# Four-layer graph network on one core: the last layer's division and clipping as eight ScalarE activations in place of one VectorE operation

## The edit

In the last layer (`ATT3`) the VectorE operation that computes `max(num, 0) * rden` over 128 x 512 elements is taken out. ScalarE computes the same numbers as `Relu(rden * num)`, one activation of 128 x 64 for each of the eight tiles, with the tile's column of `rden` as scale. They stand in ScalarE's list behind the exponents `ex` of the next item and ahead of the fourth `below` of that item. The waits move with them; the semaphore `att_done` is now counted up by ScalarE for this layer. The first and the third layer keep VectorE's operation.

```diff
@@ block.vector
             def att_F(f, par):
                 if not f:
                     return
-                if f[0] != MEAN:
+                if f[0] in (ATT0, CHAN):
                     r = spread(rden[:, :, 0], D) if f[0] in ATT else rden[:]
                     dve.wait_ge(S["rden_done"], avg_item(*f))
                     dve.wait_ge(S["filled_done"], avg_item(*f))
...
-                    if f[0] == ATT3:
-                        v.scalar_tensor_tensor(out=dx[:, par], in0=num[:, par, :, 0:D], scalar=0.0, in1=r,
-                                               op0=ALU.max, op1=ALU.mult).then_inc(S["att_done"], 1)
@@ block.scalar
+            def att_F(f, par):
+                if f and f[0] == ATT3:
+                    act.wait_ge(S["rden_done"], avg_item(*f))
+                    act.wait_ge(S["filled_done"], avg_item(*f))
+                    act.wait_ge(S["x_done"], 16 * (item(*f) - 2))
+                    for t in range(T):
+                        last = s.activation(dx[:, par, t], num[:, par, t, 0:D], ACT.Relu, scale=rden[:, t, 0:1])
+                    last.then_inc(S["att_done"], 1)
@@ step of block.scalar
                 below_B(b, other, 2, 3)
                 elu_F(f)
                 ex_B(b, other)
+                att_F(f, other)
                 below_B(b, other, 3, 4)
                 evac_M(m, half, 1)
```

## The computation

```python
h = jnp.maximum(_layernorm(x), 0.0)
h = jnp.einsum('bnf,of->bno', h, W)
e_i, e_j = h @ a[:64, 0], h @ a[64:, 0]
e = leaky_relu(e_i[:, :, None] + e_j[:, None, :], 0.2)
e = where(adj > 0, e, MASK_VAL)
attention = softmax(e, axis=2)
x = x + relu(einsum('bij,bjo->bio', attention, h))
```

## Where the time went without the edit

| | |
|---|---|
| time, median of 3 runs | 528.7 us (526.22 to 528.86) |
| the profiled execution: its own time, its span | 529.05 us, 527.2 us |
| PE, busy | 456.0 us (86%) |
| DVE, busy | 442.2 us (84%) |
| ACT, busy | 340.8 us (65%) |
| POOL, busy | 112.8 us (21%) |

### Profiler output for the unedited kernel

The page is one execution under the profiler, slowest core; times in us unless marked ns, Lnnn a source line. Parts: engine busy times, 40 slices in busy tenths (PEclk is TensorE's granted clock), DMA queues, the critical chain, the costliest instruction groups (busy, mean ns, idle before and its releaser), DMA issues.

```text
span 527.2 us, 21839 instructions
## 1 busy us (share of the span) xinstructions
PE 456.0 (86%) x9940; PEld 427.4 (81%) x9940; DVE 442.2 (84%) x837; ACT 340.8 (65%) x739; POOL 112.8 (21%) x95
## 2 busy tenths in 40 slices
PE   1669999999989987785886998989989799999995
PEld 1458889988889886784786998989979689988895
DVE  3698999999986687887679888889699989999882
ACT  1564889888883654465555566753777578787851
POOL 2201112122122255543321111111101202222000
PEclk9967999999998998999699798999999899999999
DMA  7600010011122222341101111101101111110112
GB/s 247 249 11 2 4 22 11 16 22 24 23 44 43 44 42 43 54 71 22 21 2 21 21 23 21 22 2 22 22 1 24 23 42 42 44 25 22 43 44 62
DMA packets 10364, 20.37 MB, mean 39 GB/s; under 512 B 2720, under 2 KB 2720, under 8 KB 9760
## 3 DMA queue, kind: packets, MB, share of 16 engines
q0 software_dynamic: 5616, 10.23, 11.3%
q1 hardware_dynamic: 3600, 4.52, 2.5%
q10 hardware_dynamic: 1056, 4.23, 2.1%
HBM read 6.65 MB, written 2.10 MB: 17 GB/s over the span
## 4 chain that ended last, share of the span: by engine, by line
DVE 35%; PE 33%; ACT 17%; issue 6%; POOL 1%; ACTq 0%; DVEq 0%; POOLq 0%
PE acc L1045 9%; PE acc L1048 8%; PE acc L1053 7%; ACT below L829 6%; PE pj L983 5%; DVE hits L440 4%; DVE hits L448 4%; DVE rden L534 4%; DVE rest L485 3%; DVE low L493 3%; ACT h L795 2%; PE tp L967 1%; DVE var L362 1%; DVE cent L355 1%; DVE lnsum L347 1%
## 5 line engine op out<-in xcount | busy, mean ns | idle before, releaser
L1045 PE MATMUL acc<-top,hits 128*128 128x65 bf16 x1024 | 193.4, 195 | 14.5 <-DVE hits L448 14.5
L1045 PE MATMUL acc<-rest,hits 128*128 128x65 bf16 x1024 | 193.2, 196 | 0.0
L1048 PE MATMUL acc<-low,hits 128*128 128x65 bf16 x1024 | 193.2, 194 | 0.0
L1048 PE MATMUL acc<-rest,hits 128*128 128x65 bf16 x1024 | 193.1, 195 | 0.0
L1048 PE MATMUL acc<-top,hits 128*128 128x65 bf16 x1024 | 193.0, 194 | 0.0
L1045 PE MATMUL acc<-low,hits 128*128 128x65 bf16 x1024 | 192.9, 194 | 0.0
L1053 PE MATMUL acc<-top,maskT 128*128 128x64 bf16 (+1 forms) x1024 | 145.7, 212 | 5.3 <-DVE low L493 5.3
L1053 PE MATMUL acc<-rest,maskT 128*128 128x64 bf16 (+1 forms) x1024 | 145.4, 212 | 0.0
L1053 PE MATMUL acc<-low,maskT 128*128 128x64 bf16 (+1 forms) x1024 | 145.2, 210 | 0.0
L829 ACT ACTIVATE below<-s1bc,hp 128x1024 int8<-128x1024 f32 x128 | 142.3, 1140 | 0.3 <-DVE smx L395 0.2
L1045 PEld LDWEIGHTS acc<-top,hits 128*128 128x128 fp8e4 x1024 | 101.3, 99 | 26.7 <-DVE hits L448 16.3
(11 more groups left out here) (142 smaller groups left out, 937.4 us busy)
## 6 DMA issues: line engine op xcount, KB each, us to landing
x<-dx POOLq DMA_DIRECT2D x31, 256.0 KB, 3.3
hits<-in_adj ACTq DMA_DIRECT2D x4, 1024.0 KB, 8.7
x<-betas POOLq DMA_DIRECT2D x8, 256.0 KB, 3.3
out_x<-x SPq DMA_DIRECT2D x8, 256.0 KB, 2.6
x<-in_x SPq DMA_DIRECT2D x1, 1536.0 KB, 14.8
x<-in_x SPq DMA_DIRECT2D x2, 256.0 KB, 2.9
betas<-in_L_gnn_ln_beta SPq DMA_DIRECT2D x1, 256.0 KB, 25.4
acol<-in_L_gnn_a ACTq DMA_DIRECT2D x4, 0.2 KB, 2.5
```

The costliest lines, as they stand in the source:

```text
L1045: mm(acc[:, c, o:o + V], C[:, par, j, rowt], cuts[s_][:, j, 0:V], start=(j == 0 and s_ == 0), stop=False)
L1048: last = mm(acc[:, c, o + V:o + VQ], miss[:, par, j, rowt], cuts[s_][:, j, V:VQ], start=False, stop=(j == T - 1 and s_ == 2))
```

## On the chip

The edit cost 1.1% of the run time.

The changed kernel takes 529.75 us (median of 20 runs, 528.13 to 535.88), the kernel before 525.67 us (median of 20 runs, 523.12 to 529.19). The ratio on record is 1.0106, with a 95% interval of 1.0077 to 1.0134, which is 5.6 us slower, and 4.0 to 7.0 by the interval. The two medians are 4.1 us apart and the two means 4.8.

A forecast was written before the change was run, and what follows sets the result against it. The prediction took a chain through projection, hp, below, hits and TensorE's next item to bound the last layer's steps. Losses of 0.1 + 3.3 + 0.3 + 1.3 = 5.0 us gave 533.7 us, range 530.8 to 536.3.

The forecast's parts named there:

- What VectorE saves is worth nothing in the regular step: Last layer, steady step: VectorE's 0.67 us saved buys next to nothing, as its first hits need ScalarE's two below anyway.
- The strongest case for a faster kernel: VectorE, busy some 13 of 14 us, sets the pace; seven removals of 0.67 us against 1.3 give 525.3 us; faster: 0.02.
- The size of the eight activations: ScalarE's added work per item: 2.02 us as in layer three, counted as 1.9 since the next one overlaps the last.
- The loss per regular step: Four steps after the first: 1.9 us of activations less about 1.07 of slack before hp, 0.83 each, together 3.3 us.
- A later hT: Projection's input in the last layer: hT comes later and may hold up the projection, but inside the same delay.
- The first step: First of the five last-layer steps: 1.8 us of slack before hp against 1.9 us of activations, a loss of 0.1 us.
- The step of the last item's masks: Step without a next item to project: VectorE's time saved and the later below nearly cancel, 0.3 us as an estimate.
- The end: Dx feeds the addition to x without overlap: 0.69 us becomes 2.02 plus a crossing of about 0.06, 1.3 us more.

## Afterwards

### Why the forecast of about 1% slower was right, and which terms were off

The words used here: a step is the time from one copy of the projection (`hp`, ScalarE) to the next, about 16 us in the last layer; `ex` are the exponents, `below` the sign masks that ScalarE writes, `hits` the masks that VectorE makes of them and TensorE's matmuls read, `num` ScalarE's copies of TensorE's results. Of the last layer's steps, four are regular and alike, one ahead of them still holds work of the third layer (the first step), and the step that makes the masks of the last item has no next item to project.

The main cause of the loss is the place of the eight activations: they stand between ex and hp in ScalarE's list and take 1.9 us, where ScalarE had 1.0 to 1.1 us to spare, its wait for TensorE's projection ahead of hp. In the changed kernel this wait is gone. The pace is then set by a loop of ScalarE and VectorE alone (hp, below, hits, cent, sq, below, hits, pre, ex, the activations, hp), and TensorE waits 0.5 to 0.6 us for its input hT in four steps, a wait that it did not have before. Four regular steps took 66.80 us instead of 63.87: a loss of 2.93 us, the largest part of the whole.

That it is a threshold and not the amount of work is shown by two runs. With four of the eight tiles on ScalarE at the same place, 0.95 us of work, the four steps took 63.87 us, as before, and ScalarE's wait before hp shrank from 1.10 to 0.15 us. With all eight activations a step later, behind num, where ScalarE waits 1.34 us anyway, they took 64.37 us.

- **What VectorE saves is worth nothing in the regular step.** Forecast, and shown: with VectorE's 128x512 operation left out and nothing given to ScalarE, the four steps took 63.87 us and the kernel 524.77 us against 524.54. VectorE then waited for below. The strongest case for a faster kernel, VectorE busy for 13 of 14 us and so setting the pace, fell with this run: a high busy share did not mean that the engine set the pace.
- **The size of the eight activations.** The forecast took 2.02 us from eight like them in layer three, and 1.9 net of overlap; the trace has 2.00 us, and the next operation starts 1.91 us after the first of them. The Trainium skill, page "ScalarE: Activation LUTs", section "What ACT_TABLE_LOAD costs", gives 186 ns + 0.833 ns per column, 93 ns for a [128,1] operand, and an overlap of 93 ns between neighbours; from these eight with 64 columns are estimated at 2.01 us. By that rule, the trace agrees.
- **The loss per regular step.** Forecast 0.83 us each, 3.3 together; measured 0.73 and 2.93. The tenth that was missed is the overlap of hp with the num ahead of it: num starts at 461.08 and takes 0.50 us, hp starts at 461.48. When hp had waited for the projection, there was no such overlap.
- **A later hT.** The forecast named it and put it inside the same delay. That holds: TensorE waits for hT, but hp starts right behind num and does not wait for the projection, so in the regular steps hT costs nothing of its own.
- **The first step.** Forecast 0.1 us, by a wait of 1.8 us before its hp. In the profile of the change the step took 20.70 against 20.68 us. But that rests on the clock: in both traces TensorE's clock was at 1.2 GHz for a part of the step (0.50 in 416 to 418 us), and the projection came late. In two traces at full clock the wait before this hp was 1.09 us and not 1.84. In a second execution of the change without this, the step took 18.89 us, against 18.19 us in the kernel that had the activations behind num and the same clock: 0.70 us, the loss of the other steps.
- **The step of the last item's masks.** This term failed: 0.3 us was the forecast, on the argument that VectorE's saved 0.6 us would nearly cancel the later below. It measured 0.87 us. VectorE's first hits did start 0.6 us sooner relative to hp (6.61 against 7.20 us behind it), but z, the next link, then waited 0.55 us for a result of TensorE (pj), and ex came 9.18 us behind hp in both kernels. So nothing was saved. Counted from hp, ScalarE's last below ended 1.75 us later (17.32 against 15.57 us). Before, VectorE was busy until 0.92 us after that end; in the change it waited for below and started 0.03 us after it. So the last hits, and with them TensorE's last item, came 0.86 us later. The rows are those of the changed kernel, and the last hits of the kernel before:

```profile
503.43 0.24 DVE L417 TENSOR_SCALAR z<-hp,pj 128x8 f32<-128x8 f32 x1 [0.55 <-PE pj L1022]
...
512.23 0.69 DVE L440 TENSOR_TENSOR hits<-below,maskT 128x512 int32<-128x512 int32 x1 [0.78 <-ACT below L826]
```

```profile
508.92 0.69 DVE L440 TENSOR_TENSOR hits<-below,maskT 128x512 int32<-128x512 int32 x1
```

- **The end.** Forecast 1.3 us, measured 4.00 - 2.68 = 1.32 us from the last num to the addition to x. With the last item's division left to VectorE it was 2.68 us again. That kernel's ratio to before was 1.0085 (1.005 to 1.012) instead of 1.0106; the intervals overlap, so the 1.3 us rest on the traces.
- **The clock.** Not forecast. In one of two traces of the change TensorE's clock fell to 1.2 GHz after the 1.6 us wait for the last item's masks, and the stretch took 1.5 us longer; in the other trace it stayed at 2.4 GHz. It is no fixed part of the change, and whether the longer wait (0.8 us before) makes it more frequent is open. Six of the 20 executions of the change took 535.2 to 535.9 us, as long as the one with the low stretch; whether they had it is not on record. The Trainium skill, page "TensorE: Matmul & The Clock Gate", Part 1, section "What's actually happening", calls the number of slow matmuls at the start of a kernel run-variable for the same kernel; the two traces show the like in mid-kernel, with a slow stretch in one and none in the other.

The sum in the second execution: 2.92 for the four steps, 0.87, 1.32 and 0.70 for the first step at full clock, 5.8 us; without the last term, where the clock is low at that step, 5.1 us. The measured ratio (1.0106, 1.0077 to 1.0134, or 4.0 to 7.0 us) holds both and cannot choose between them. The forecast of 5.0 us, a ratio of 1.0095, had the right mechanism, but its closeness is in part luck: a regular term too high by 0.4 made up for a term too low by 0.6. As a time it was 533.7 us, 4 us above the 529.75 measured, because it was added to 528.7 us, the median of three executions of the kernel before; over 20 executions that kernel took 525.67 us.

With the activations at the end of ScalarE's step the regular step was expected to recover, since they no longer stood ahead of hp. It did not, 66.49 us for four: there they delay num, through it mcol on VectorE, and TensorE waited 0.6 us in mid-stream.

### What to carry to other kernels

Before work moves to the less busy engine, find in the timeline the wait that follows the new place, on the same engine, and follow each loop that passes through the place: work up to that wait is free (0.95 us against 1.10 cost nothing here), and what exceeds it is paid in every step (1.91 us cost 0.73). When the wait is used up, the pace may be set by another loop, here one without TensorE. Ask as well what the relieved engine will wait for next; if its successor waits for a third engine, the relief is worth nothing. An operation that has nothing to overlap with at the very end costs its full difference, so the last item can stay as it was.

### What was not expected of the hardware

The same wait of TensorE, 1.6 us for the last item's masks, was followed by 1.2 GHz for some 3.4 us in one trace (granted clock 0.97, 0.50 and 0.67 in three windows of 2 us) and by no drop in two others. In the first step of the table, a wait of 3.6 or 3.7 us was followed by 1.2 GHz in all five traces that had it, and one of 2.6 or 2.7 us in none of three. The low clock also hides costs: ScalarE's wait before hp in the first step was 1.84 us with it and 1.09 us in two traces at full clock, so that 1.9 us of new work cost 0.02 us there, and 0.70 us at full clock.
